# Replanning the engine sequences of a decoder layer from other ticks and weights

### What does this kernel compute?

```python
def attn(x, w_qkv, w_o):            # q, k, v of 16 heads of 32
    q, k = rotary_apply(q, cos, sin), rotary_apply(k, cos, sin)
    scores = einsum('bhqd,bhkd->bhqk', q, k) / sqrt(32)          # causal
    return einsum('bhqk,bhkd->bhqd', softmax(scores), v) @ w_o

def ssm(ctx, z):                    # z = layernorm(x)
    u = silu(causal_conv4(in_proj_w @ ctx) + conv_b)
    dt_lo, Bm, Cm = split(x_proj_w @ u)
    delta = softplus(dt_proj_w @ dt_lo + dt_proj_b)
    # for each step t and each of the 16 states:
    #   state = state * exp(delta_t * A) + delta_t * u_t * B_t ; y_t = sum_n state * C_t
    return (y + D * u) * silu(z)

def ffn(x):
    h = gelu(bitlinear(x, w_fc), approximate=False)
    return bitlinear(h, w_proj)     # layer norm, absmax quantisation, ternary weights

x = x + attn(layernorm(x)); x = x + ssm(ctx_1024, layernorm(x)); x = x + ffn(layernorm(x))
```

### What does the change do?

Only the constants change from which the plan is made. The instructions, their shapes and the buffers stay; what may differ is the order of the items in each engine's list, the PSUM bank of a matmul item, and the number of filler transposes. A larger number places an item later. The largest moves: `v` on TensorE 9.1 ticks later, `rz` on TensorE 3.5 earlier, `ht` on ScalarE (the direct term's copy out of PSUM alone; the other `ht` are read by VectorE) 9 later, `skip` 2 earlier, `delta` 4.5 earlier on VectorE (first batch) and 4.8 later on GpSimd (the other batches).

```diff
 WEIGHT = {'pe': {
...
-        'v': 5.5,
-        's': 0.8,
+        'v': 14.6,
+        's': 1.1,
...
-        'rz': -4.9,
+        'rz': -8.4,
...
  'act': {
...
-         'skip': 6.3,
-         'ht': -0.0,
+         'skip': 4.3,
+         'ht': 9.0,
...
  'dve': {
...
-         'delta': 0,
+         'delta': -4.5,
...
-         's': -0.8,
+         's': -0.5,
...
- 'pool': {'delta': 0,
+ 'pool': {'delta': 4.8,
...
  'sp': {
...
-        'fxload': 0,
+        'fxload': -0.5,
...
 FRONT = [                                  # second batch
...
-  'rot': [-97, -93, -80, -76, -50, -46, -32, -28],
+  'rot': [-100.2, -96.2, -83.2, -79.2, -53.2, -49.2, -35.2, -31.2],
...
 SSM_FRONT = [                              # second batch
...
-  'bcload': [-40, -28, -16, -4, 8, 20, 32, 44, 56, 68, 80, 92, 104, 116, 128, 140],
+  'bcload': [-39.9, -27.9, -15.9, -3.9, 8.1, 20.1, 32.1, 44.1, 56.1, 68.1, 80.1, 92.1, 104.1, 116.1, 128.1, 140.1],
...
                                            # last batch
-  'dt': [-114.0, -110.0, -106.0, -102.0],
+  'dt': [-118.2, -110.0, -106.0, -102.0],
...
 ATTN_END = [                               # last batch
...
- {'resid': [-4.5], 'wo': [5.1, 7.1, 8.9, 9.3], 'ln2a': [15.5], 'ln2b': [18]}]
+ {'resid': [-4.5], 'wo': [5.1, 7.1, 8.9, 9.3], 'ln2a': [24.2], 'ln2b': [18]}]
```

### Where does the old version spend its time?

The page is one execution under the profiler, slowest core; times in us unless marked ns, Lnnn a source line. Parts: engine busy times, 40 slices in busy tenths (PEclk is TensorE's granted clock), DMA queues, the critical chain, the costliest instruction groups (busy, mean ns, idle before and its releaser), DMA issues. The chain is left out here.

```text
span 1132.7 us, 18945 instructions
## 1 busy us (share of the span) xinstructions
PE 1003.6 (89%) x6034; PEld 760.6 (67%) x6034; DVE 958.9 (85%) x1351; ACT 793.3 (70%) x1529; POOL 625.1 (55%) x509
## 2 busy tenths in 40 slices
PE   7998988999988999789899985887888998989997
PEld 5555666669664668556567664676767776878886
DVE  5758898996998869998986789899999999998654
ACT  4656756765786776888767696827988978984432
POOL 1369485554536796456738831569655655544401
PEclk9999999999988999899999986997899999989999
DMA  5325356364435545323555460420111110000000
GB/s 194 114 76 171 109 151 184 105 198 152 116 103 182 154 131 168 103 81 106 167 190 159 139 194 6 175 105 26 41 47 34 38 33 32 26 16 19 10 19 19
DMA packets 59360, 115.91 MB, mean 102 GB/s; under 512 B 8880, under 2 KB 13232, under 8 KB 58240
## 3 DMA queue, kind: packets, MB, share of 16 engines
q1 hardware_dynamic: 59264, 114.70, 32.4%
HBM read 90.42 MB, written 24.25 MB: 101 GB/s over the span
## 5 line engine op out<-in xcount | busy, mean ns | idle before, releaser
L1248 POOL TENSOR_TENSOR hb<-du,b_bc 128x1024 f32<-128x1024 f32 (+1 forms) x160 | 314.8, 1987 | 160.6 <-PE ps L1708 160.6
L1795 DVE TENSOR_TENSOR_SCAN hb<-ps,hb 128x1024 f32<-128x1024 f32 (+1 forms) x128 | 257.4, 2013 | 33.3 <-ACT ps L1377 20.0
L1377 ACT ACTIVATE ps<-delta,a_neg 128x511 f32<-128x511 f32 (+2 forms) x320 | 180.6, 600 | 79.5 <-DVE hb L1795 73.3
L1817 DVE SCALAR_TENSOR_TENSOR y_acc<-ps,ct,y_acc 128x512 f32<-128x512 f32 x256 | 181.2, 740 | 24.5 <-PE ps L1708 23.8
L1708 PE MATMUL ps<-ident,hb 128*128 128x128 f32 x1088 | 160.1, 288 | 43.8 <-DVE hb L1795 12.7
L1708 PEld LDWEIGHTS ps<-ident,hb 128*128 128x128 f32 x1088 | 127.8, 147 | 72.1 <-issue 14.2
L1487 ACT ACTIVATE p_q<-ps,m_col 128x512 f32<-128x512 f32 (+3 forms) x256 | 131.5, 530 | 20.9 <-DVE m_col L1892 12.2
L1639 PE MATMUL ps<-xn_t,w_ring 128*128 128x512 f32 x256 | 117.9, 604 | 0.8 <-DVE o_t L1908 0.6
L1766 PE MATMUL ps<-t_fc,xq_hi 128*128 128x512 f32 x256 | 106.2, 415 | 3.2 <-DVE hq_lo L2007 3.2
L1682 PE MATMUL ps<-ident,p_q 128*128 128x128 f32 x640 | 91.9, 287 | 14.4 <-ACT p_q L1487 7.2
L1503 ACT ACTIVATE p_t<-ps 128x512 f32<-128x512 f32 x160 | 88.2, 605 | 22.9 <-PE ps L1682 22.6
(11 more groups left out here) (151 smaller groups left out, 2016.5 us busy)
## 6 DMA issues: line engine op xcount, KB each, us to landing
w_ring<-in_w_attn SPq DMA_DIRECT2D x32, 512.0 KB, 3.7
qk_d<-hl SPq DMA_DIRECT2D x64, 256.0 KB
q_st<-qk_d SPq DMA_DIRECT2D x128, 128.0 KB, 2.8
b_bc<-bc_d SPq DMA_DIRECT2D x48, 256.0 KB, 3.9
k_st<-qk_d SPq DMA_DIRECT2D x64, 128.0 KB, 2.7
k_st<-qk_d SPq DMA_DIRECT2D x128, 64.0 KB, 2.3
x_in<-in_x SPq DMA_DIRECT2D x16, 256.0 KB, 2.9
raw_fc<-in_w_fc SPq DMA_DIRECT2D x4, 1024.0 KB, 9.2
```

Source lines behind the costliest of these rows:

```text
L1248: nc.gpsimd.tensor_tensor(piece_of(e, hi, lo).rearrange("p (a n) -> p a n", a=2), du[b % 2][:, 2 * h:2 * h + 2, lo:hi], b_bc[:, i % BC_RIN ...
L1377: ins = nc.scalar.activation(factors(j, hi, lo)[:, (hi - lo) * m + start:(hi - lo) * (m + 1)], delta[b % 2][:, et, lo + start:hi], ACT.Exp ...
L1795: v.tensor_tensor_scan(h, d, h, 0.0, ALU.mult, ALU.add).then_inc(scan_done, 1)
L1817: v.scalar_tensor_tensor(out=y, in0=bank(kind, r, tb), scalar=ct[:, b % 2, tb, n:n + 1], in1=y, op0=ALU.mult, op1=ALU.add).then_inc(y_free ...
```

### How fast was the old version?

| what | value |
|---|---|
| median of 3 runs | 1136.28 us (1136.28 to 1139.82) |
| the profiled execution, its own time | 1134.52 us |
| its span in the trace | 1132.7 us |
| mean granted TensorE clock | 0.953 |
| TensorE busy | 1003.6 us (89%), 6034 matmuls and transposes |
| VectorE busy | 958.9 us (85%) |
| ScalarE busy | 793.3 us (70%) |
| GpSimd busy | 625.1 us (55%) |

### Faster or slower?

About level: a run takes 0.32% less time than it did.

The kernel after takes 1132.51 us (median of 12 runs, 1129.79 to 1135.98) against 1136.19 us for the kernel before (12 runs, 1132.80 to 1139.82). The ratio is 0.9968, with a 95% interval of 0.9955 to 0.9982: faster by 3.7 us. Timed a second time on another occasion the ratio was 0.9966 (0.9952 to 0.9981). A ratio is worked out from all runs of both kernels, so a gain in us taken from it can differ by up to 0.8 us from the difference of the two medians.

A forecast was written before the change was run, and what follows sets the result against it. TensorE and VectorE were taken to share the limit, so the order in which TensorE serves VectorE decides the idle time left. The sum was 1136.3 - 6 + 1 = about 1131 us, range 1118 to 1145.

The forecast's parts named there:

- the V projection: TensorE: V items placed 9 ticks later free transposes and scores for VectorE; about 6 us of 30.8 us waits goes.
- The reciprocals: Earlier softmax reciprocal broadcasts attack the 12.1 us that ScalarE waits for them; no separate gain was given.
- The last norm: Last batch's second norm, placed later; counted with direct term and delta, together giving or taking a microsecond or two.
- the other moves: Direct term, delta and last norm: may give or take a microsecond or two; entered in the sum as +1 us.
- The way to the other side: V late at a batch boundary, or more VectorE waits like 5.3 us; two on the path make 1147 us.

### Why the time came out as forecast, and for another reason

**Direction and size were right.** 1131 us was forecast with a range of 1118 to 1145, faster by over 0.3% with a chance of 0.50; 1132.5 us was measured, 3.7 us less where 5 were expected. That is 0.32%, with an interval of 0.18 to 0.45%, so whether it is over 0.3% is not settled. The reasons given for the gain were wrong, so the agreement of the numbers is luck and no support for them.

**The main cause.** ScalarE loads a table, for 1.28 us, each time it changes between silu (the gates), exp (the scan's factors) and gelu (the feed-forward). The last batch's second norm stands later in the plan, and with that three silu gates of the last batch stand together on ScalarE rather than in three visits between exp and gelu items. That saves three table loads of 1.28 us (93 where there were 96), 3.8 us of ScalarE's time, in a stretch where the chain of waits ran through ScalarE's loads. Grouping those gates by hand in the kernel before, with every other engine's list unchanged, took 1134.2 us for 1136.9 (ratio 0.9978); setting them apart by hand in the kernel after took away the whole gain (1.0027 where the kernel after has 0.9968), though the norm stayed in its new place. In the three traces with the gates apart the chain of waits passes a silu load and two exp loads between 790 and 800 us; in the five with them grouped it passes none there. The traces put the same price on it: from the attention's last add to the third tile's output 101.9 to 103.0 us with the gates apart, in three kernels, and 98.5 to 99.3 us with them grouped, in five.

**The step that failed: the V projection.** The prediction let TensorE's V projection, put 9 ticks later, stand no longer ahead of transposes and scores that VectorE wants, and took 6 us off the 30.8 us that VectorE waits for them (23.8 for the scan's transposed states, 7.0 for the scores). Those two waits rose instead, to 36.5 + 7.7 = 44.2 us. And with only three numbers changed, the norm's and the two for the direct term on ScalarE, the time was 1132.4 us, beside 1132.3 us for the whole change: everything in the attention part, V included, brought nothing that the timing can show beside these three. The step failed for two reasons. The size of a weight was read as the size of a move: the plan picks among the items that are ready, keeps `rot`, `v` and `wo` in one queue, and with V's weight alone changed it moves one of 16 V items on TensorE, by three places (with the whole change seven of them, by four places at most). And the waits were read as time to be had: VectorE's wait for state transposes grew by 12.7 us while its wait for the scan's factors shrank by 7.1 us (20.0 to 12.9), with no difference in the time that the runs show. An idle gap in front of an engine that shares the limit with another can change its name and length and leave the end where it is. The sum had a second weak step: the prediction said that only part of the 6 us shortens the path, and subtracted all 6.

**The reciprocals.** The earlier broadcasts of the softmax reciprocals were to cut into the 12.1 us that ScalarE waits for them; it waits 14.7 us after, and their number is one of the ten that made no difference together.

**The last norm was in the sum, with the wrong weight.** It was one of "the other moves" (direct term, delta, last norm) that might give or take a microsecond or two, and the sum had them cost 1. Alone it gave 1.7 us (ratio 0.9985, 0.9969 to 1.0000), and with the two numbers for the direct term 3.6 us (0.9968, 0.9957 to 0.9979); the intervals overlap, so it is not shown that those two numbers add anything. What was not read is what stands behind it on ScalarE: the trace before has 96 table loads in all, 16 of them between 760 and 815 us, and an item that decides when gates become ready decides how many there are. The Trainium skill says in "ScalarE: Activation LUTs", under "Rules for kernel authors", to group functions by table set and do all of one set before switching; the traces agree, with 1.28 us a load and three loads worth 2.8 us of the stretch when only the gates were moved.

**The way to the other side.** V landing late, or two more waits of VectorE like the longest of 5.3 us for the scan's factors, were to make it 1147 us. ScalarE's wait for V fell from 23.4 to 17.1 us, and VectorE's longest wait for factors from 5.3 to 2.6 us. The real way to the slower side was not named: without the norm's number the other moves made the kernel slower (1139.3 us, 1.0023).

**What stays open.** The grouping is worth 2.5 us in the surroundings of before (0.9978), but 6.7 us in those of after (1.0027 against 0.9968), where the stretch accounts for 4.6 (103.0 to 98.5). The traces put more of it behind the third tile's output: from there to the last output it is 267.6 us with the gates set apart, and 264.8 and 266.0 us in the two traces of the kernel after. Setting the gates apart by hand also put the fourth one gelu item further back than it stands before, and what that costs by itself was not measured. The intervals leave room for part of the gap. The two kernels with the attention's and direct term's numbers but the gates apart are 2.6 and 3.1 us slower than before by their ratios; the ten attention numbers alone were not run, nor the two for the direct term, so whether the direct term's copies cost only with the gates apart is not known. The granted clock is no answer: between 870 and 1030 us it is 0.95 before and 0.98 in the first trace of the kernel after, but 0.95 again in its second trace, at the same time.

```profile
870.00:1030.00 160.00, 142.86 (x740) 117.36 (x739) 154.44 (x259) 132.35 (x184) 88.88 (x118) 0.98 0.09 27
```

```profile
870.00:1030.00 160.00, 145.90 (x739) 120.47 (x738) 153.77 (x257) 131.92 (x182) 89.15 (x118) 0.95 0.09 27
```

### What carries over to other kernels?

When only an order changes, look first for costs that depend on neighbours: ScalarE's table loads above all, since an item placed between two of another function costs up to two loads wherever it stands on the path. Follow a moved item to the items that become ready behind it, on every engine, rather than ranking moves by the size of their numbers. And test an order by moving two items by hand in one engine's list: that told cause from company here, where the totals of waits pointed the wrong way.

### What was not expected of the hardware?

A table load stands in the trace as 1.28 us with next to nothing lost around it: the copy of the transposed activations ends at 789.05 us (788.46 + 0.59), the load starts at 789.06 and the gate at 790.36. The Trainium skill, in "ScalarE: Activation LUTs" under "What ACT_TABLE_LOAD costs", puts about 1380 ns of drain beside the 1283 ns; the 1283 ns agree, and no such drain shows in these rows, so the measurement decides: 1.28 us each. The three loads saved by moving two gates in the kernel before shortened the stretch by 2.8 us, which is less than three times 1.28.

```profile
788.46 0.59 ACT L1536 ACTIVATE xq_hi<-ps 128x512 fp32r<-128x512 f32 x1
```

Two kernels with the same lists up to 790 us reached the end of the attention 2.2 us apart (761.54 us before, 763.76 us with the gates grouped). Between 155 and 165 us the granted clock is 1.00 in the first and 0.83 in the second, and VectorE is busy there for 9.41 and 7.70 us (before, then gates grouped):

```profile
155.00:165.00 10.00, 7.34 (x48) 4.73 (x41) 9.41 (x8) 3.97 (x7) 7.70 (x6) 1.00 0.49 148
```

```profile
155.00:165.00 10.00, 7.34 (x27) 3.89 (x26) 7.70 (x7) 3.79 (x6) 6.85 (x5) 0.83 0.49 151
```

That is not the whole cause: the kernel with the norm's number alone has the same lists up to the end of its attention and 1.00 in that window, and reached it at 763.94 us. What makes the offset stays open. But an offset of 2 us between two traces ahead of a stretch says nothing of the change: the 2.1 us by which the kernel after comes late to the end of its attention are of that size, and the timing found no cost there.
